# A transformer block: table and bias loads moved ahead of the normalisation, the sums' transfers to ScalarE's queue, small products to one accumulator bank

**Profiler page.** The page is one execution under the profiler, slowest core; times in us unless marked ns, Lnnn a source line. Parts: engine busy times, 40 slices in busy tenths (PEclk is TensorE's granted clock), DMA queues, the critical chain, the costliest instruction groups (busy, mean ns, idle before and its releaser), DMA issues.

```text
span 394.1 us, 4483 instructions; the slowest of 8 cores (389.0 to 394.1 us)
## 1 busy us (share of the span) xinstructions
PE 311.9 (79%) x1696; PEld 119.4 (30%) x1696; DVE 273.2 (69%) x404; ACT 187.6 (48%) x245; POOL 88.1 (22%) x89
## 2 busy tenths in 40 slices
PE   0397995957798998878729869688998999989970
PEld 0134442321122222212103223123345454454430
DVE  6977534548888875898817858575335778589947
ACT  4483411013445444345435867678624356588121
POOL 6615500000202102128422077124301101000003
PEclk9998999886999999999987999699998999999995
DMA  5700799940000396521970360000000000000004
GB/s 138 223 0 3 134 200 220 200 54 0 0 3 0 58 215 126 154 89 27 215 157 2 123 179 1 0 3 0 2 0 0 2 2 0 0 2 0 0 0 160
DMA packets 11940, 26.49 MB, mean 67 GB/s; under 512 B 6864, under 2 KB 8912, under 8 KB 10896
## 3 DMA queue, kind: packets, MB, share of 16 engines
q1 hardware_dynamic: 11792, 26.20, 28.9%
q10 hardware_dynamic: 128, 0.02, 0.0%
HBM read 24.47 MB, written 1.70 MB: 66 GB/s over the span
## 4 chain that ended last, share of the span: by engine, by line
PE 38%; issue 23%; DVE 19%; DMA 7%; ACT 7%; POOL 3%; SPq 1%; ACTq 1%; DVEq 0%; POOLq 0%
PE ring L821 8%; PE ring L803 8%; DVE ring L1078 6%; DMA bias<-tab 6%; PE acc L734 5%; DVE zp L1085 5%; PE ring L719 3%; PE ring L785 3%; POOL zp L612 2%; PE acc L631 2%; PE ring L675 2%; ACT zp L916 2%; DVE qk L420 2%; PE ring L702 1%; DVE zp L1020 1%
## 5 line engine op out<-in xcount | busy, mean ns | idle before, releaser
L916 ACT ACTIVATE zp<-zp 128x1024 f32<-128x1024 f32 x64 | 66.9, 1053 | 74.7 <-DVE zp L1085 56.4
L1078 DVE CUSTOM_DVE_ANT_1 ring<-ring,bias 128x1024 f32<-128x1024 f32 x64 | 77.2, 1248 | 24.6 <-PE ring L702 18.9
L1085 DVE TENSOR_TENSOR zp<-ring,bias 128x1024 f32<-128x1024 f32 x56 | 67.3, 1217 | 10.0 <-PE ring L719 9.6
L734 PE MATMUL acc<-zp,v 128*64 128x512 f32 x256 | 70.9, 634 | 1.5 <-ACT zp L916 1.5
L719 PE MATMUL ring<-qk 64*128 64x512 f16 x384 | 55.7, 398 | 12.8 <-ACT zp L907 5.7
L612 POOL TENSOR_TENSOR zp<-zp,bias 128x1024 f32<-128x1024 f32 x8 | 18.9, 2359 | 121.5 <-ACT zp L907 121.5
L675 PE MATMUL ring<-xn,room 128*128 128x512 f16 x144 | 35.1, 394 | 6.2 <-DVE qk L1055 2.1
L803 PE MATMUL ring<-xn,room 128*128 128x512 f16 x144 | 31.9, 379 | 0.7 <-DVE xn L411 0.7
L702 PE MATMUL ring<-qk 64*128 64x512 f16 x128 | 20.4, 395 | 12.9 <-DVE cm L1078 4.9
L888 ACT ACTIVATE qk<-ring,qkb 128x1024 f16<-128x1024 f32 x8 | 8.9, 1113 | 43.8 <-PE ring L675 43.8
L719 PEld LDWEIGHTS ring<-qk 64*128 64x128 f16 x384 | 14.9, 96 | 48.5 <-DVE cm L1078 13.4
(11 more groups left out here) (143 smaller groups left out, 407.6 us busy)
## 6 DMA issues: line engine op xcount, KB each, us to landing
bias<-tab SPq DMA_DIRECT2D x16, 952.0 KB, 14.0
room<-L_ffn_W SPq DMA_DIRECT2D x2, 2304.0 KB, 10.8
room<-L_conv_qkv_w SPq DMA_DIRECT2D x1, 1728.0 KB, 11.7
t<-x SPq DMA_DIRECT2D x3, 512.0 KB, 8.3
out<-t SPq DMA_DIRECT2D x6, 256.0 KB, 2.1
qk<-L_conv_proj_w SPq DMA_DIRECT2D x2, 288.0 KB, 9.2
qk<-ct ACTq DMA_DIRECT2D x16, 1.0 KB
sums<-xo SPq DMA_DIRECT2D x14, 2.0 KB, 2.1
```

The lines of the kernel that those rows point to most:

```text
L734: last = nc.tensor.matmul(acc[SEAT * hh:SEAT * (hh + 1), f, :], v[:, j, 2 * p + hh, :], zp[:, (u * NT + j) % Z, hh, :], start=j == 0, stop ...
L916: nc.scalar.activation(probs(u, tile), probs(u, tile), ACT.Exp, scale=SCALE).then_inc(S["p_ready"], 1)
L1078: nc.vector.tensor_tensor_reduce(out=image(buf[:, :]), in0=image(buf[:, :]), in1=max_bias(u, hh, i), scale=1.0, scalar=-3.0e38, op0=ALU.ad ...
L1085: nc.vector.tensor_tensor(lines(probs(u, j)), image(buf[:, :], 2), score_bias(u, j), ALU.add)\
```

**Old kernel.**

| | before |
|---|---|
| time, median of 2 runs | 412.5 us (411.58 to 413.43) |
| the profiled execution | 395.77 us, span of its slowest core 394.1 us |
| PE / DVE / ACT / POOL busy | 79% / 69% / 48% / 22% |
| granted TensorE clock, slowest core | 0.945 |
| bias loads (16 of 952 KB), median issue to landing | 14.0 us |
| idle of DVE for the first bias (L1078), for the sums (L1098) | 5.5 us; 11.0 us in 2 waits |
| idle of PE before the spread of the reciprocals (L752), for DVE | 8.7 us in 3 waits |

**Computes.**

```python
# x: (8, 384, 32, 32); 8 heads of 48; 1024 tokens per image
x = x + attention(_ln_c(x))
#   bias = gelu(rel @ mlp_w1 + mlp_b1) @ mlp_w2 + mlp_b2     (relative positions, one value per head)
#   attn = softmax(q * scale @ k.T + bias);  out = attn @ v @ proj_w + proj_b
t = tokens(x)
t = t + ffn(_ln_t(t))
#   bitlinear: W -> sign(W - mean of its group of rows); y = x W^T + b; y scaled by the group's largest value
#   ffn = bitlinear(gelu(bitlinear(t, W1)), W2)
```

**Modification.** Four edits. (1) All table products stand before the means on TensorE, the two evictions of the table before the centring on VectorE. (2) The first bias's four transfers go out two from SyncE and two from ScalarE, and the second pair's all at once behind SyncE's two. (3) The transfers that turn the sums are issued by ScalarE right after its eviction of the products. (4) "ct", "rb", "gsum" and "lot" leave the ring for the second bank of `acc`; the products with the values have the first bank alone, so that a unit's first product waits for the eviction of the unit before.

```diff
-EARLY_CHUNKS = 7
+BESIDE_BANK = ("ct", "rb", "gsum", "lot")
+SIDE = RING + 1
...
-        slot = RING + count[1] % 2 if small else count[0] % RING
+        beside = step[0] in BESIDE_BANK and not small
+        slot = RING + count[1] % 2 if small else SIDE if beside else count[0] % RING
...
-        count[small] += 1
+        if not beside:
+            count[small] += 1
...
-        if slot >= RING and c == 0:
-            eng.wait_ge(S["osb_ready"], UNITS - 1 + slot - RING)
+        if slot == RING and c == 0:
+            eng.wait_ge(S["osb_ready"], UNITS)
+        if slot == SIDE and c == 0:
+            eng.wait_ge(S["tab_ready"], 2)
...
-            load_bias(0)
+            load_bias(sp, 0, range(RT // 2))
+            load_bias(sp, 1, range(RT))
-            elif kind == "sums" and at[0] < LAST:
-                turn_sums(*at)
-            elif kind == "qk":
-                if at[1] == 1:
-                    read(sp, ("qk", *at))
-                    load_bias(1, (2 * at[0], 2 * at[0] + 1))
...
-                if u >= 2:
-                    pe.wait_ge(S["osb_ready"], u - 1)
+                if u >= 1:
+                    pe.wait_ge(S["osb_ready"], u)
-                last = nc.tensor.matmul(acc[SEAT * hh:SEAT * (hh + 1), f, :], v[:, j, 2 * p + hh, :],
+                last = nc.tensor.matmul(acc[SEAT * hh:SEAT * (hh + 1), 0, :], v[:, j, 2 * p + hh, :],
...
+        pe.wait_ge(S["mlp2_in"], 16 * (RT + 1))
+        for c in range(TCH):
+            table_chunk(c)
         for f in range(2):
             means(0, f)
-        pe.wait_ge(S["mlp2_in"], 16 * (RT + 1))
-        for c in range(EARLY_CHUNKS):
-            table_chunk(c)
         for f in range(2):
             variances(0, f)
-        for c in range(EARLY_CHUNKS, TCH):
-            table_chunk(c)
...
-            nc.scalar.activation(backwards(xo[:, p, half(f)]), acc[:, f, :], ACT.Copy).then_inc(S["osb_ready"], 1)
+            nc.scalar.activation(backwards(xo[:, p, half(f)]), acc[:, 0, :], ACT.Copy).then_inc(S["osb_ready"], 1)
+            if u < LAST:
+                act.wait_ge(S["osb_ready"], u + 1)
+                if u > 0:
+                    act.wait_ge(S["rc_ready"], u)
+                for hh in range(2):
+                    row = xo[SEAT * hh + D:SEAT * hh + D + 1, p, half(f)]
+                    act.dma_start(sums[:, hh, :], row.rearrange("o (t i) -> o t i", i=HT2)).then_inc(S["sums_in"], 16)
...
         for f in range(2):
             squares(0, f)
+        act.wait_ge(S["tab_out"], 16 * RT)
+        load_bias(act, 0, range(RT // 2, RT))
         act.wait_ge(S["wqkv_in"], 16)
         high_weights(PARTS[0:KC])
...
-        for c in (0, 2, 4):
+        for c in (0, 2, 4, 6):
             pre_chunk(dve, nc.vector, c)
         for f in range(2):
             channel_sum(0, f)
-        pre_chunk(dve, nc.vector, 6)
+        dve.wait_ge(S["mlp2_in"], 16 * (RT + 1))
+        for r in range(2):
+            table_out(r)
         for f in range(2):
             centred(0, f)
...
-        dve.wait_ge(S["mlp2_in"], 16 * (RT + 1))
-        table_out(0)
-        normalise(0, 0)
-        table_out(1)
-        normalise(0, 1)
+        for f in range(2):
+            normalise(0, f)
```

More of the change, by code:

```diff
@@ L321, in program @@
     acc = es.enter_context(nc.psum_tensor("acc", [P, 2, HALF], F32))
-    tiles = [*ring, *(acc[:, f, :] for f in range(2))]
+    tiles = [*ring, *(acc[:, n, :] for n in range(2))]
     ready = [sem(f"ready{i}") for i in range(len(tiles))]
@@ L437, in program, with load_bias @@
     block = es.enter_context(nc.Block())
+    def load_bias(eng, p, parts):
+        for r in parts:
+            src = bass.AP(tab.tensor, tab.offset + 2 * p * PTS + r * PITCH, [[1, WD], [PTS, 2], [1, ROW]])
+            eng.dma_start(bias[r * WD:(r + 1) * WD, p % 2, :, :], src).then_inc(bias_in[p], 16)
     @block.sync
     def _(sp):
[L442 to L456, removed]
         def load_weights(i):
@@ L516, in _ @@
                 read(sp, ("s", *at))
-                load_bias(at[0] // 2 + 2)
+                load_bias(sp, at[0] // 2 + 2, range(RT))
         for n, (m, f) in enumerate(OUTS):
```

**Estimate beforehand.** Three places were to decide: the first loads, the softmax sums' transfers and the small products' shared bank. 4 + 9 - 1 - 8 + 4 = 8 us off 412.5 gave 404.5 us, range 396 to 412.

**Outcome.** New time over old: 1.067, so slower.

| | before | after |
|---|---|---|
| device time | 392.6 to 396.1 us | 417.7 to 423.3 us |
| ratio, measured side by side | 1 | 1.067, interval 1.056 to 1.077 |
| profiled execution / span of its slowest core | 395.8 / 394.1 us | 419.0 / 417.3 us |
| granted TensorE clock of that core | 0.945 | 0.916 |
| PE / DVE / ACT busy | 311.9 / 273.2 / 187.6 us | 319.7 / 275.4 / 189.4 us |

The kernel became slower by 6.7%.

A forecast was written before the change was run, and what follows sets the result against it.

The forecast's parts named there:

- the single product accumulator charges nothing: Products with the values in one bank: cost 0, since the eviction already ended before the next unit's first product.
- a microsecond of clock: TensorE group after unit 3's sums took 1.98 us against 1.09 in unit 1; about 1 us expected back.
- The first bias load: Kernel start: table leaves near 21 us, bias 0 lands near 48, before the first scores at about 59; gain 4 us.
- the delayed weight split: Kernel start: ScalarE's wait for the table store delays the split some 3 us; taken as even, normalisation having waited before.
- ScalarE's issues: Issuing the sums costs ScalarE 1.2 us in each of seven units, mostly inside idle time; charged 1 us.
- The sums: Unit 3's softmax sums, issued behind pair 3's bias load, land in time from ScalarE's queue; gain 8 us, about 1 for clock.
- The shared small bank: Reciprocals' spread waits for the turned maxima's eviction, 2.6 us in unit 1, likewise units 4, 5, 6; charged 8 us.
- The counter-gain of 4 us from a freer ring: Score tiles no longer queue for ring slots behind small products; 4 us given back.
- The way to the other side that was named: Sums no earlier on saturated DMA engines, shared bank's 8 us in full plus 2.7 in three units; about 417 us; slower 0.07.

**Why the prediction was wrong.**

Forecast was a gain of 8 us; measured was a loss of 6.7%, in the profiled executions 23 us (394.1 to 417.3). The main cause is the single product bank: with it alone, small products left in the ring, the kernel took 410.1 us, without it 396.5. The second cause is the spread of the reciprocals waiting in the shared small bank: putting only that back in the ring won about 9 us of 418.6. The sum also started from 412.5 us, where the kernel before takes 394.5; so the change was missed by 32 us (8 gained against 24 lost), and not only by the 14 between 404.5 and 418.6.

- **The step that failed: "the single product accumulator charges nothing: its eviction already ended before the next unit's first product."** It did not. The eviction in the trace of before runs from 119.05 to 119.63, and the product behind it, at 119.99, is unit 1's second. The first ran at 117.17, ahead of the eviction. With one bank TensorE waits 2.5 us at that seam, 17.4 us over seven units. The order of the steps tells it without a time: the products run two tiles behind the scores, so a unit's first product is issued with the third score tile, and the eviction sits on ScalarE behind the second exponential, which waits for VectorE. The second bank was what let TensorE run ahead. Moving the eviction, and the two issues of the sums that follow it, ahead of that exponential, with the single bank kept, brought the changed kernel from 418.6 to 406.4 us, nearly all of the 13.6. So the loss is not the bank as such but where its release stands in another engine's order. The Trainium skill, page "Perfetto Trace Analysis", section "Optimizing Tensor Performance", advises that independent groups of matmuls rotate through PSUM banks so that an eviction overlaps the next group; by that rule the single bank costs an exposed eviction per unit, and the trace agrees, with 2.5 us where the eviction itself lasts 0.58: the rest is the queue in front of it.

- **The clock multiplied it.** Behind five of the seven seam waits the rows show TensorE at the lower clock: the score tile after the first took 1.49 us against 0.82. In the seven units TensorE's busy time rose from 142.5 to 159.9 us at granted 0.96 and 0.88. The prediction had a microsecond of clock for one 7 us stall that it hoped to remove, and none for the waits that it added.

- **The first bias load: mechanism right, size too large.** The table left at 20.34 us (forecast 21), the first maximum ran at 59.10 without a wait (forecast 59), and the delayed weight split cost nothing (the first projection began at 33.83 instead of 34.42). But the 4 us credited were TensorE's idle time before a score tile. With only the early table, the two bias queues and ScalarE's issues of the sums, the maximum came 5.9 us earlier, the following projection 2.2 and unit 0's eviction 1.8: TensorE had its projections to do all the same, and waited the same 2.07 us for VectorE ahead of that one in both kernels.

- **The sums: failed.** Expected were 9 us from a queue without bias loads in front. From ScalarE's queue unit 3's sums landed 14.6 us after issue, from SyncE's 15.5 in the kernel before; VectorE still stood 7.3 us for them in the kernel with both accumulator banks and the small products in the ring, 7.98 before. While the 3.8 MB of bias are under way the sums' two transfers of 2 KB are slow from either queue. With the sums alone put back on SyncE's queue the kernel took 416.9 us, not to be told from the changed one. The Trainium skill, page "DMA: Bandwidth & Descriptors", section "Issuing engines are not separate DMA queues", says that transfers run on the same 16 DMA engines and interleave whichever engine started them; the nearly equal landing times agree. The shorter wait in the changed kernel (3.35 us) is no gain of the queue: the sums took as long, but VectorE came to them 11.7 us after their issue instead of 8.0, the seam's delay lying between, and with the sums on SyncE's queue the longest wait was 3.7 us, no more than that.

- **ScalarE's issues: charged 1 us, too little by the rows.** In the kernel with both accumulator banks and the small products in the ring the last of the seven units took 25.5 us against 23.3: the 1.2 us of issues delay ScalarE's eviction of a weight transpose, TensorE waits 2.43 us for it instead of 0.88, and its next tile takes 1.46 us instead of 0.82. These 2.2 us use up the 1.8 that the start had gained; the kernel took 396.5 us against 394.5.

- **The shared small bank: right in kind, and right in the size of its cost.** The prediction charged 8 us for four meetings in which a small product has to wait for the turned maxima. All four came: the spread in units 1, 4 and 6 (2.0, 2.4 and 2.2 us; in unit 4 the reciprocals themselves came late before that) and the weight transposes in unit 5 (2.6 us), 9.2 us together. Putting the spread back won about 9. The counter-gain of 4 us from a freer ring did not show in the total: with the eviction put first and the spread back in the ring, the shared bank still holding the turned maxima and the transposes, the kernel took 397.1 us, no less than without the shared and the single bank. So in net the shared bank cost 8.5 us (418.6 against 410.1) where 4 were forecast. At the first seam it is 0.7 us ahead of that kernel (unit 1's first product at 114.65 against 115.39), and by the last eviction 0.4 behind (294.2 against 293.8); why was not followed.

- **The way to the other side that was named** (sums no earlier, the shared bank's cost in full and in three more units, a loss of 4.5 us) was right on the sums, but it rested on the same false zero for the product bank. Its terms do not make its 417 us either: 412.5 - 4 + 1 + 8 - 4 and 2.7 for each of three units is 421.6.

**What to carry to other kernels.**

Before an alternating accumulator is made single, find in the trace the first product of the next group and the eviction of the last one, count instructions to be sure which product it is, and look at what stands in front of the eviction on its engine; if that is something a third engine releases late, move the eviction ahead of it first. The same holds for a bank shared by small products: two of them issued back to back are as far apart as the eviction of the first, however short each is. A transfer that suffers from heavy traffic was not helped here by another queue; to issue it before the traffic, or to hold the traffic back, is the next thing to try, and no run here did. A DMA issue on a compute engine is work in that engine's order: look at what it delays. And a wait is put down in the profile to what ended last: of 8.7 us put down to the turned maxima in the kernel with the eviction first, 2.4 were theirs, and the rest was waiting for the sums.

**What the runs showed of the hardware.**

The lower clock is not tied to the length of a single wait. In the changed kernel the seven seam waits are 2.54, 2.87, 2.89, 2.54, 2.53, 2.70 and 1.34 us; behind the first five TensorE's tiles ran slow (four products of 1.97 or 1.98 us against 1.08, one score tile of 1.49 against 0.82), behind the last two the product took 1.08 us as ever. With the single bank alone the product took 1.08 us behind waits of 2.54 and 2.90 and 1.98 behind one of 2.87. There the busy time in the seven units is 151.3 us against 144.3 with both banks, and 159.9 in the changed kernel, for the same work; the seam waits are 17.6 us, so the clock added 7 us to them. And two transfers of 2 KB landed 14.6 to 15.5 us after their issue while 3.8 MB of bias were moving, from either queue.
